# Attention and ConvNeXt block in one kernel: stores of the projection stage issued by SyncE, residual stored in two parts, first image quantized and placed earlier

### What is the reference?

```python
# layer 0: window attention with fake quantization (fq: round to 8 bits by the tensor's or the row's maximum)
xw = x.reshape(B, C, r1, WS, r2, WS).transpose(0, 2, 4, 3, 5, 1).reshape(B * r1 * r2, n, C)
qkv = quant_linear(xw, Wqkv, bqkv)              # fq(x) @ fq(W, axis=0).T + b
...
attn = softmax(fq(fq(q @ k.T) + bias))
out = (attn @ v)                                # back to (windows, n, C)
out = quant_linear(out, Wout, bout)             # <- the projection stage
out = out.reshape(B, r1, r2, WS, WS, C).transpose(0, 5, 1, 3, 2, 4).reshape(B, C, H, W)
# layer 1: ConvNeXt block on that image
residual = x
y = depthwise_conv_7x7(x, dw_w) + dw_b
y = layernorm(y) ; y = gelu(y @ w1 + b1) ; y = grn(y) ; y = y @ w2 + b2
return residual + y
```

### What was edited?

SyncE now issues the loads of the attention output and the stores of y and r in one order: per image a load, the store of the first four of seven residual chunks, a load, the store of y, the store of the remaining residual. ScalarE asks for the two parts of the residual at step 0 and at step 8. The first six units are loaded without waiting for stores. GpSimd quantizes units 0 and 1 before it sets the ones rows, and units 2 and 3 before it stores the conv weights' line. DVE places four of the first image's eight bands before it waits for the reduction, and four after the scale chain. `quantize` and `place` are otherwise the same functions, moved up.

```diff
--- before.py
+++ after.py
@@ -1039,7 +1039,7 @@
         ch, c2p, lst = s.sem("p5_chain"), s.sem("c2_psum_done"), s.sem("line_stored")
         ld = [s.sem(f"o_loaded{k}") for k in range(2)]
         sty = [s.sem(f"y_stored{k}") for k in range(2)]
-        strr = [s.sem(f"r_stored{k}") for k in range(2)]
+        strr = [[s.sem(f"r_stored{k}_{p}") for p in ("top", "rest")] for k in range(2)]
         oqd, tr, otd = s.sem("o_quantized"), s.sem("o_transposed"), s.sem("oT_placed")
         ym, yh, ye, rm, re = s.sem("y_product"), s.sem("y_hi_done"), s.sem("y_lo_done"), s.sem("residual_product"), s.sem("r_evacuated")
         ar, otz = s.sem("y_allmax"), s.sem("oT_zeroed")
@@ -1049,6 +1049,7 @@
             at = image[0:rows, ROWS - 1 - row, PITCH - 1:PITCH]
             return bass.AP(at.tensor, at.offset, [list(at.ap[0])] + [[-x, n] for x, n in steps])
         NY = (QP + 1) // 2
+        RTOP = 4
 
         def images(eng, image):
 
@@ -1068,15 +1069,41 @@
                     sp.dma_start(d[:], src).then_inc(wl, 16)
             sp.wait_ge(ones, 3)
 
-            def image(i, first):
-                for k in range(2):
-                    for hf in range(2):
-                        u = 4 * i + 2 * k + hf
-                        if not (first and k == 0):
-                            sp.wait_ge(oqd, u - 1)
-                        for h in range(2):
-                            sp.dma_start(oi[hf][64 * h:64 * h + N], s.od[bass.ds(u, 1)].rearrange("u h n j w f -> (u h) n j w f")[h]).then_inc(ld[hf], 16)
-            peeled(sp, IMG // 2, image)
+            def load(u, hf, first):
+                if not first:
+                    sp.wait_ge(oqd, u - 1)
+                for h in range(2):
+                    sp.dma_start(oi[hf][64 * h:64 * h + N], s.od[bass.ds(u, 1)].rearrange("u h n j w f -> (u h) n j w f")[h]).then_inc(ld[hf], 16)
+
+            def store_r(m, k, part, lo, hi):
+                dst = s.rd[bass.ds(m, 1)].rearrange("i (t p) n -> (i p) t n", t=2)
+                sp.dma_start(dst[:, :, lo:hi], r[k][:, :, lo:hi]).then_inc(strr[k][part], 16)
+
+            def image(i, loads):
+                for k in range(2):
+                    m = 2 * i + k
+                    if loads(k):
+                        load(2 * m + 6, 0, False)
+                    sp.wait_ge(re, 2 * NTC * m + 2 * RTOP)
+                    store_r(m, k, 0, 0, RTOP * TCH)
+                    if loads(k):
+                        load(2 * m + 7, 1, False)
+                    sp.wait_ge(ye, NY * (m + 1))
+                    sp.dma_start(s.yd[:, :, bass.ds(m, 1)].rearrange("b p i c x q -> p (b i) (c x q)"),
+                                 y[k][:].rearrange("p (b c) x q -> p b (c x q)", c=CB)).then_inc(sty[k], 16)
+                    sp.wait_ge(re, 2 * NTC * (m + 1))
+                    store_r(m, k, 1, RTOP * TCH, TOK)
+
+            for u in range(6):
+                load(u, u % 2, u < 2)
+            with sp.Fori(0, IMG // 2 - 2) as i:
+                image(i, lambda k: True)
+            image(IMG // 2 - 2, lambda k: k == 0)
+            image(IMG // 2 - 1, lambda k: False)
+            for k in range(2):
+                sp.wait_ge(sty[k], 16 * IMG // 2)
+                for part in range(2):
+                    sp.wait_ge(strr[k][part], 16 * IMG // 2)
 
         @blk.gpsimd
         def _(pool):
@@ -1084,44 +1111,39 @@
             link(nc.gpsimd.memset(tick[:], 0.0))
             for k in range(2):
                 link(nc.gpsimd.memset(oi[k][:], 0.0))
+            def quantize(u, hf, first):
+
+                pool.wait_ge(ld[hf], 16 * (u - hf) + 32)
+                if not first:
+                    pool.wait_ge(tr, UB * (u - 1))
+
+                nc.gpsimd.tensor_tensor(tick[:, hf + 1:hf + 2], tick[:, 0:1], tick[:, 0:1], ALU.add)
+                nc.gpsimd.tensor_scalar(oq[hf][:].rearrange("p j w f -> p (j w f)"), oi[hf][:].rearrange("p j w f -> p (j w f)"),
+                                        col(s, INVO), OFF, ALU.mult, ALU.add).then_inc(oqd, 1)
+
+            def image(i, first, has_next):
+                for k in range(2):
+                    m = 2 * i + k
+                    if has_next(1):
+                        for hf in range(2):
+                            quantize(2 * m + 4 + hf, hf, False)
+
+            for u in range(2):
+                quantize(u, u, True)
+            pool.wait_ge(oqd, 2)
             pool.wait_ge(otz, 6)
             for k in range(2):
                 link(nc.gpsimd.memset(ot[k][0][CK:CK + NPART, 1:HW + 1, PITCH - HW:PITCH], 1.0))
             pool.wait_ge(ch, LMAX)
             nc.gpsimd.partition_all_reduce(ma[:], mp[:], P, RMAX).then_inc(ar, 1)
+            pool.wait_ge(ar, 1)
+            for u in range(2, 4):
+                quantize(u, u % 2, False)
             pool.wait_ge(ch, LCH)
             for x in range(2):
                 for t in range(2):
                     nc.gpsimd.dma_start(s.gd[x, t * CK:(t + 1) * CK, :], lines[x][:, t, :]).then_inc(lst, 16)
-
-            def quantize(u, hf, first):
-
-                pool.wait_ge(ld[hf], 16 * (u - hf) + 32)
-                if not first:
-                    pool.wait_ge(tr, UB * (u - 1))
-
-                nc.gpsimd.tensor_tensor(tick[:, hf + 1:hf + 2], tick[:, 0:1], tick[:, 0:1], ALU.add)
-                nc.gpsimd.tensor_scalar(oq[hf][:].rearrange("p j w f -> p (j w f)"), oi[hf][:].rearrange("p j w f -> p (j w f)"),
-                                        col(s, INVO), OFF, ALU.mult, ALU.add).then_inc(oqd, 1)
-
-            def image(i, first, has_next):
-                for k in range(2):
-                    m = 2 * i + k
-                    if has_next(1):
-                        for hf in range(2):
-                            quantize(2 * m + 4 + hf, hf, False)
-                    pool.wait_ge(ye, NY * (m + 1))
-                    pool.wait_ge(re, 2 * NTC * (m + 1))
-                    pool.dma_start(s.yd[:, :, bass.ds(m, 1)].rearrange("b p i c x q -> p (b i) (c x q)"),
-                                   y[k][:].rearrange("p (b c) x q -> p b (c x q)", c=CB)).then_inc(sty[k], 16)
-                    pool.dma_start(s.rd[bass.ds(m, 1)].rearrange("i (t p) n -> (i p) t n", t=2), r[k][:]).then_inc(strr[k], 16)
-
-            for u in range(4):
-                quantize(u, u % 2, u < 2)
             images(pool, image)
-            for k in range(2):
-                pool.wait_ge(sty[k], 16 * IMG // 2)
-                pool.wait_ge(strr[k], 16 * IMG // 2)
             pool.wait_ge(lst, 64)
 
         @blk.tensor
@@ -1196,8 +1218,8 @@
                         if x == 2 * NTC:
                             break
                         act.wait_ge(rm, 2 * NTC * m + x + 1)
-                        if not first and x == 0:
-                            act.wait_ge(strr[k], 16 * i)
+                        if not first and x in (0, 2 * RTOP):
+                            act.wait_ge(strr[k][x // (2 * RTOP)], 16 * i)
                         mt = x % 2
                         nc.scalar.activation(r[k][:, mt, x // 2 * TCH:(x // 2 + 1) * TCH], pr[0:CK, x % 2, 0:TCH], ACT.Identity,
                                              scale=s.syc[:, mt:mt + 1], bias=c2[:, mt:mt + 1]).then_inc(re, 1)
@@ -1210,6 +1232,17 @@
                 for t in range(2):
                     v.memset(ot[k][t][:], 0.0).then_inc(otz, 1)
                 v.memset(y[k][:, :, :, QP], 0.0).then_inc(otz, 1)
+            def place(m, k, b, early):
+
+                dve.wait_ge(tr, NWIN * m + b + 1)
+                if not early and b == 0:
+                    dve.wait_ge(ym, NY * (m - 1))
+                    dve.wait_ge(rm, 2 * NTC * (m - 1))
+                for t in range(2):
+                    src = pt[0:CK, b % 2, :, 64 * t:64 * t + N].rearrange("p w (y x) -> p w y x", x=WS)
+                    dst = backwards(ot[k][t], 7 * b + 1, [[WS, NWIN], [PITCH, WS], [1, WS]], CK)
+                    v.tensor_scalar(dst, src, OFF, None, ALU.subtract).then_inc(otd, 1)
+
             dve.wait_ge(otz, 6)
             link = chain(dve, ch)
             dve.wait_ge(wl, 16 * 6)
@@ -1245,6 +1278,9 @@
             link(v.tensor_tensor(c2[:], pc[0:CK, :], b2[:], ALU.add))
             link(v.tensor_reduce(mp[0:CK, 1:2], line[:], AX.XY, ALU.max, apply_absolute_value=True))
             assert link.count[0] == LMAX, link.count[0]
+            dve.wait_ge(ones, 5)
+            for b in range(NWIN // 2):
+                place(0, 0, b, True)
             dve.wait_ge(ar, 1)
 
             link(v.tensor_scalar(ma[:, 0:1], ma[:, 0:1], C * (QMAX + 1) ** 2, None, ALU.add))
@@ -1258,20 +1294,8 @@
             link(v.tensor_copy(lines[0][:], line[:]))
             link(v.tensor_tensor(lines[1][:], line[:], lines[0][:], ALU.subtract))
             assert link.count[0] == LCH, link.count[0]
-            dve.wait_ge(ones, 5)
-
-            def place(m, k, b, early):
-
-                dve.wait_ge(tr, NWIN * m + b + 1)
-                if not early and b == 0:
```

(39 more changed lines are left out.)

### What did one profiled run look like?

The page is one execution under the profiler, slowest core; times in us unless marked ns, Lnnn a source line. Parts: engine busy times, 40 slices in busy tenths (PEclk is TensorE's granted clock), DMA queues, the critical chain, the costliest instruction groups (busy, mean ns, idle before and its releaser), DMA issues. The chain is left out here.

```text
span 5206.8 us, 116329 instructions
## 1 busy us (share of the span) xinstructions
PE 4047.9 (78%) x40394; PEld 2563.9 (49%) x40394; DVE 3995.9 (77%) x6728; ACT 3275.6 (63%) x5602; POOL 1512.0 (29%) x1844
## 2 busy tenths in 40 slices
PE   1687776775787878787746658998589999999999
PEld 1333544543566666666635534444245545455554
DVE  7797999999898989898855540000789999999985
ACT  0675777773788878888736653444456666666663
POOL 0201111111666656666533210000222222222210
PEclk9997778776899999999967779999689999999999
DMA  7773666664333333333257777887222222222222
GB/s 309 204 206 105 156 169 160 164 162 107 86 86 87 83 79 87 86 84 80 60 181 266 274 254 271 291 278 252 69 76 77 93 75 88 85 88 85 83 61 67
DMA packets 227947, 725.14 MB, mean 139 GB/s; under 512 B 30346, under 2 KB 128138, under 8 KB 206794
## 3 DMA queue, kind: packets, MB, share of 16 engines
q1 hardware_dynamic: 203402, 589.58, 38.7%
q0 software_dynamic: 24128, 130.26, 6.9%
HBM read 428.25 MB, written 291.50 MB: 138 GB/s over the span
## 5 line engine op out<-in xcount | busy, mean ns | idle before, releaser
L852 POOL TENSOR_TENSOR exp_lo<-exp,exp_hi 128x294 f16<-128x294 f32 x1024 | 780.6, 786 | 501.0 <-ACT exp_hi L923 498.2
L1614 PE MATMUL out_psum<-gelu_hi,w_parts 128*128 128x448 f16 x2016 | 605.1, 355 | 58.7 <-DVE w_parts L1790 31.4
L1650 ACT ACTIVATE gelu_pair<-h_psum,b_rows,w_unscale 128x448 f32<-128x448 f32 x448 | 324.5, 728 | 413.1 <-PE h_psum L1566 225.8
L929 ACT ACTIVATE attn_int<-p_psum,scalars 128x588 int8<-128x588 f32 x512 | 384.7, 751 | 278.7 <-PE p_psum L455 254.4
L948 DVE SCALAR_TENSOR_TENSOR logit_int<-attn_int,scalars,bias_products 128x588 f16<-128x588 int8 x512 | 504.7, 986 | 70.6 <-ACT attn_int L929 30.8
L1686 DVE BATCH_NORM_STATS2 ln_stats<-z_img 128x6 f32<-128x192 f32 x448 | 125.9, 344 | 558.2 <-DMA z_img<-zd 557.6
L894 PE MATMUL o_psum<-a_v,exp_hi 128*128 128x34 f16 x6144 | 382.9, 179 | 211.4 <-DVE a_o L972 198.5
L1350 PE MATMUL conv_psum<-c_in,toeplitz 128*128 128x448 f16 (+1 forms) x2304 | 467.5, 364 | 64.5 <-DMA dwb<-in_L_conv_dw_b_dram 64.5
L1566 PE MATMUL h_psum<-ln_parts_T,w_hi 128*128 128x448 f16 x2016 | 495.0, 355 | 17.2 <-DVE w_in L1749 15.4
L1614 PE MATMUL out_psum<-gelu_lo,w_parts 128*128 128x448 f16 x1344 | 475.6, 354 | 0.0
L894 PEld LDWEIGHTS o_psum<-a_v,exp_hi 128*128 128x128 f16 x6144 | 340.4, 96 | 270.7 <-issue 200.7
(11 more groups left out here) (313 smaller groups left out, 9721.0 us busy)
## 6 DMA issues: line engine op xcount, KB each, us to landing
k_diag<-kd SPq DMA_DIRECT2D x128, 384.0 KB, 5.1
toeplitz<-gd SPq DMA_DIRECT2D x48, 1024.0 KB, 16.9
yd<-y_out POOLq DMA_DIRECT2D x16, 2880.0 KB, 26.3
c_in<-yd SPq DMA_DIRECT2D x24, 1920.0 KB, 9.4
zd<-c_out POOLq DMA_DIRECT2D x24, 1792.0 KB, 14.0
z_img<-zd SPq DMA_DIRECT2D x16, 2688.0 KB, 9.3
x_chunk<-in_x_dram SPq DMA_DIRECT2D x12, 3136.0 KB, 10.5
x_img<-in_x_dram SPq DMA_DIRECT2D x16, 2352.0 KB, 15.9
```

The costliest lines, as they stand in the source:

```text
L852: last = nc.gpsimd.tensor_tensor(el[r][:, :, 2 * a, 0:N], src[:, :, a], eh[r][:, :, 2 * a, 0:N], ALU.subtract)
L929: nc.scalar.activation(a1[l % 2][:].rearrange("p (g n) -> p g n", g=G), pp[:, 0:G, 0:HG * N], ACT.Copy, scale=col(s, CP)).then_inc(a1d, 1)
L1614: last = nc.tensor.matmul(po[:, t, 0:TCH], w, hx[:, f, cols], start=f == 0 and x == 0, stop=f == NF - 1 and x == len(steps) - 1)
L1650: nc.scalar.activation(h[y // 2 % 3][:, y % 2], ph[:, y % 3, 0:TCH], ACT.Gelu, scale=k1[:], bias=b1[:, f:f + 1]).then_inc(hd, 1)
```

### How fast was the old version?

| | us |
|---|---|
| median of 3 runs | 5212.44 (5204.4 to 5225.97) |
| profiled execution, its own time | 5209.07 |
| span of the profile | 5206.8 |
| TensorE busy | 4047.9 (78%) |
| DVE busy | 3995.9 (77%) |
| ScalarE busy | 3275.6 (63%) |
| GpSimd busy | 1512.0 (29%) |
| store of y, 2880 KB, GpSimd's queue, issue to landing | 26.3 |
| store of r, 2352 KB, GpSimd's queue, issue to landing | 34.6 |

### What did the forecast say?

The prediction took the projection stage to be bound by its own stores. Gains of 71 (images), 13 (head), 3 (image 0) and 6 us (last stores) sum to 93 us: forecast 5119 us, range 5072 to 5175.

### Faster or slower?

The kernel needs nearly the same time, 0.33% less.

The changed kernel takes 5203.42 us (median of 19 runs), the kernel before 5217.18 us (19 runs). The ratio is 0.9967, with a 95% interval of 0.9957 to 0.9978: faster by 14 to 17 us, a third of a per cent, where 93 us were forecast with a range that ended at 5175 us. The profiled executions span 5206.8 us before and 5206.4 us after. They are single executions out of runs that scatter by 25 us, so what follows compares stretches inside them, not their ends.

A forecast was written before the change was run, and what follows sets the result against it.

The forecast's parts named there:

- The step that failed: Projection stage, images: reordered and split stores remove 70% of the 102 us over the last image's pace, 71 us gained.
- 20.7 us of transfers per image: Projection stage: DMA engines busy 0.75 of 387 us, 290 us of work over 14 images, so some waiting stays.
- the 102 it wanted to share out: Projection stage: 14 images at 27.6 us each take 102 us more than at the last image's 20.35 us.
- The rival that the prediction named: Projection stage: SyncE's one queue makes each image cost 34 us instead of 27.6, about 5290 us; slower had chance 0.05.
- The head: Before the first image: earlier quantization and placing bring the first eviction from 2667.41 to near 2654, 13 us gained.
- 3 more within image 0: First image of the projection stage: early loads spare it about 3 us, an allowance.
- the scale chain: Ahead of the first image: chain some 3.2 us later, with the first eviction following it by about 6 us.
- The end of the stage: Projection stage's last stores: part of them goes out earlier, about 6 us gained, an allowance.

### Why was the prediction wrong?

**The step that failed.** The prediction read that ScalarE waits 114.7 us for stores to land, and took the waits for a matter of when stores are issued and how they are cut. From the DMA engines' mean busy share, 0.75, it worked out 20.7 us of transfers per image, as long as the compute, and so counted 71 us of gain over the images. This term is the step that failed: it measured nothing. From the end of image 0 to the end of image 15 the stage took 411.6 us before and 412.0 us after. (The prediction's 27.6 us per image divide a window of 387 us by 14; from eviction to eviction these 14 images take 391.3 us, 27.9 each. That adds 4 us to the 102 it wanted to share out and is not what failed.)

**The main cause is the shape of the loads, 49 rows each.** With loads of 49 rows the stage ran at 27.44 us per image before the change, at 27.46 after it, at 27.38 with the new order of the stores issued by GpSimd, and at 27.44 with only the first image's work moved. With the changed kernel and nothing but its loads taken apart into 48 rows and 1 row, it ran at 22.88 us per image, and the kernel took 5128.07 us, 0.9834 (0.9811 to 0.9857) of the kernel before. The same split on the kernel before left it at 27.09 us per image and 0.9965. So both are needed: with the loads split, the change's stores gain 4.2 us per image (27.09 to 22.88), which is 63 us over 15 images and near the 71 us that the prediction gave them; the loads of 49 rows withheld all of it. With the loads split, each part of the change alone gave some of it: the residual in two parts on GpSimd's queue ran at 25.50 us per image, the whole residual on SyncE's queue at 24.77.

**Why these loads bind** is read from the traces. The mean of 0.75 hides two groups of engines. The DMAs of 49 rows run on 7 of the 16: with only these loads running the share stood at 0.43. In the kernel before, the loads hold 21.1% of all 16 engines' time and the stores 53.4%; on the loaded 7 this is 21.1 x 16/7 + 53.4 = 102%, on the other nine 53%. Another order of the stores takes no bytes off those 7, and none of the orders changed the pace. The packet records bear this out: between 2700 and 3000 us of the kernel before, 16 or 17 packets are under way for 46% of the time and only 6 to 8 for 39%, and in 95% of the latter at least one of them belongs to a store. So the last packets of the stores trail on the loaded 7 while the other nine have nothing to do. In the changed kernel it is 6 to 8 for 37% of the time; with its loads split it is never so few. But another limit stands close behind in the kernel before, since it gained only 0.35 us per image when its loads went over 16 engines.

**Where the waits went.** The wait for the residual's store did vanish, 88.5 to 0 us. It came back in front of the store of y, 26.2 to 133.2 us, and GpSimd, which had waited 14.2 us for loads, waited 246.1 us for them. With the loads split these two fell to 67.3 and 79.1 us. A wait on a DMA names the buffer that was asked for last, and not what makes the transfer long.

**The rival that the prediction named** was SyncE's one queue, with loads behind 2.9 MB stores, at 34 us per image. The hold is real: the issue of the residual's rest lasted 20.64 us behind the store of y, and the next store of y left 11 us after it was ready. But the pace stayed at 27.46 us, and the hold was not what decided. Issued by GpSimd without that hold, the changed order took 5205.22 us, like the changed kernel's 5203.42; and with the loads split, the fastest kernel still had holds of 14 to 15 us.

**The head** is the work ahead of the first image: DVE's chain of scales, which waits in its middle for a reduction across partitions on GpSimd, and the first quantizations and placings. The prediction had the first eviction near 2654 us, 13 us gained, and 3 more within image 0. Measured: 2660.93, 6.5 us gained, and image 0 ending 10.5 us earlier. Quantization and placing do run early as said, but the scale chain, forecast 3.2 us later (2648), ended 11.1 us later than before, at 2656.27, because the reduction starts 11.2 us later. These are the reduction's row of the kernel before and GpSimd's rows of the changed kernel:

```profile
2640.04 0.37 POOL L1091 PARTITION_ALL_REDUCE y_all_max<-y_part_max  x1 [10.21 <-DVE y_part_max L1246]
...
2635.72 2.83 POOL L1121 TENSOR_SCALAR o_int<-o_in,scalars 128x3072 f16<-128x3072 f32 x1
2638.60 5.47 POOL L1136 MEMSET oT<- 3x3136 bf16 x2
2651.26 0.37 POOL L1138 PARTITION_ALL_REDUCE y_all_max<-y_part_max  x1 [7.19 <-issue]
2658.41 0.18 POOL L1120 TENSOR_TENSOR tick<-tick 1x1 f32<-1x1 f32 x1 [6.78 <-issue]
```

DVE's operand is ready at 2637.81. The quantization of unit 1 waits for its load until 2635.46, the ones rows (a memset in `oT`) follow and end at 2644.07, 6.3 us after the operand. Then 7.19 us pass ahead of the reduction for which the profile shows no releaser ("issue"), and 6.78 us behind it. With the head alone changed the first gap was 7.40 us, and with the changed order issued by GpSimd 6.92. In the kernel before, GpSimd waited 10.21 us for DVE at this place and the reduction started 0.2 us after DVE's last operand: if such a gap was there too, it was hidden in that wait. The Trainium skill, "GPSIMD Engine Reference", section "2.1 Instruction dispatch", puts an instruction-memory load of about 6 us, with no visible instruction, in front of the first call to a freshly loaded kernel. The 7.19 us are near that and as invisible, but that they are such a load no run here shows. With the head alone changed the kernel took 0.9977 (0.9962 to 0.9992) of the kernel before, 12 us, so the head is most or all of the measured 14 us.

**The end of the stage** was given 6 us by the prediction and lost 4.4: from the last eviction to the convolution's first matmul 37.2 us pass before, 41.6 after. With the head alone changed it was 37.5, so the head is not the reason; with the changed order issued by GpSimd it was 40.1, so the order of the stores probably took part. These are single executions, and what in the order costs the time stays open.

**Still open.** Why the split loads gain so little on the kernel before is not shown. With them only 6 to 8 packets are under way for no more than 2% of the time, and its engines have a share of 0.94, but move 275 GB/s, where the fastest kernel moved 329; a load packet lasts 863 ns against 494 with loads of 49 rows. With the loads split, SyncE's queue and the residual in two parts each proved worth about 2 us per image (2.3 to 2.6, and 1.6 to 1.9), but GpSimd's queue also cuts the store of y into other packets than SyncE's, and the runs don't tell which of the two makes it slower.

### What carries over to other kernels?

Before the DMA engines' mean share is read as room, ask over how many engines each DMA runs: find a stretch where one kind of transfer runs alone, and read its share as k of 16. Then add up the busiest engine and not the mean, and prove it with a run that changes nothing but the spread, since a share counts packets under way and not bytes. Several orders of work that all give the same pace are the sign of a bound that none of them touches. A row count such as 49, whose largest divisor up to 16 is 7, is worth splitting (48 and 1), but here the split paid only together with the other order and queue of the stores, so try the pair and not each alone. And work moved on GpSimd ahead of a reduction across partitions cost about 7 us more than its busy time here, so leave room for such a gap.

### What did the runs show of the hardware that was not expected?

- Spreading a load over 16 engines did not make it faster while nothing else ran. Alone, 49 rows on 7 engines moved 171 GB/s at a share of 0.43; 48 rows on 16 engines moved 161 GB/s at a share of 0.96, with a packet of 12,288 bytes at 1166 ns against 498. Among the stores the same split did make it faster (8.3 us per unit against 10.2). The Trainium skill, "SBUF — State Buffer", section "Door 1: The DMA port swizzle", says that partitions 0 to 63 reach only 8 of 16 DMA ports, and gives 196 GB/s measured for such a transfer of 1 MiB; each load here goes to partitions 0 to 48 or 64 to 112, and both measured rates lie under that figure. No run here changed the partitions.
- The same store of y (2880 KB) goes as packets of mostly 4800 bytes from GpSimd's queue and of 960 bytes from SyncE's; 4800 bytes took 224 ns, five packets of 960 took 245 ns (49 each, means over the images). On SyncE's queue the next issue behind it was held for 20.64 us.
- A quantity that looked like spare capacity, 0.45 of the DMA engines busy while compute ran, was 7 engines with packets of loads and of trailing stores, and nine with none.
